# Expert work of an attention and mixture-of-experts kernel in blocks of 256 tokens in place of slots of 128

## The chip, the cores and the metric

The kernel runs on one core of one Trainium2 chip. The metric is the device time of one execution in microseconds (us); lower is better. The names of the profile are used for the engines: PE is TensorE (PEld its weight loads), DVE is VectorE, ACT is ScalarE, POOL is GpSimd and SP is SyncE, which here only issues DMAs.

## The reference

The input is x with 8 batches of 512 tokens and 128 features, all in float32. Cut to what matters:

```
xn = layernorm(x)
K, Q, V = split(xn @ W_KQV.T)                 # 16 heads of 8
Q, K = rope(Q), rope(K)
s = softmax(causal(Q K^T / sqrt(8))) V @ W_O.T

t = xn * rsqrt(mean(xn^2) + eps) * norm_scale
logits = t @ gate_w + gate_b                  # 8 experts
w = softmax over the 2 largest logits, 0 elsewhere
for each expert e:                            # first layer 128 -> 512, second 256 -> 128
    h = t @ w1[e] + b1[e];  g = min(h[::2], 7);  l = clip(h[1::2], -7, 7)
    acc += w[:, e] * ((g * sigmoid(1.702 g) * (l + 1)) @ w2[e] + b2[e])
out = x + s * silu(xn + acc)
```

The reference runs each expert over each token; the kernel runs each token only through its two experts.

## The kernel before

**Stages.** The kernel normalizes the 4,096 rows, computes the logits and, for each token, the two experts and the rows that its two copies take in a buffer sorted by expert (`route`, L750 to L786). Each expert starts at a multiple of 128 rows, so 8,192 copies fill at most NF = 72 slots of P = 128 rows (L55). The buffer `sorted_d` is zeroed by four DMAs, then 64 indirect DMAs of GpSimd (L552) scatter the rows. After the expert work 64 indirect DMAs (L566) gather the results, and the mixing writes the output.

**One hand-written order for all engines.** `timeline()` (L68) lays events into iterations of STEPS = 40 steps. In iteration i the attention of batch i is computed, and that of batch i+1 is prepared: in each step TensorE writes a bank of scores keys by queries (`score_keys_by_queries`, L956), ScalarE takes its exponential (L602), TensorE writes a bank of scores queries by keys of the next batch (L985, mask L994), and VectorE takes its row maxima (L794 to L799). TensorE may be two steps ahead of both readers. Every engine walks through the same list and handles the events that are its own, in order: `Q`, `V`, `OT`, `AT`, `WO` and `mT` (projections and transposes), `pv` (values by probabilities, L1029), `sel` (GpSimd sets the probabilities above the diagonal to zero, L520), `sum`, `rest`, `low` (GpSimd cuts float32 into three bfloat16 parts, L345 to L351). The parts of batch i+2 are written to memory in step 22 and come back as nine stack loads (L427) in step 25 and nine in step 39.

**Expert work** lies in iterations 1 to 5, 15 slots (`SLOTS`) an iteration. For slot n, which starts at step k:
- `xload`, five steps ahead: SyncE loads 64 KB of sorted rows into `xs` (L445).
- `wcopy`, k-1: ScalarE copies the expert's 840 columns of weights into `chosen` (L663), by an expert number read at run time.
- `F`, k: TensorE computes the second layer and its bias for slot n-LAG (L1089, L1091) and transposes the rows of slot n (L1094) into one PSUM bank; ScalarE copies the bank to `slot` (L670), and SyncE stores the result (`yout`, L448).
- `H`, k+2, and `H2`, first in k+3: the first layer in four matmuls of 128 columns, two in each step (L1101 and L1037), all into one bank. VectorE reads it in k+3: two instructions for `glu` (L860) and two for `lin` (L864).
- `tanh` and `lift`, k+4: ScalarE's tanh (L675); GpSimd adds a bias to each half of `lin` (L540) and multiplies by `glu` (L544).
- `glu`, k+6: VectorE forms the hidden activations (L874).

A float32 matmul is two passes on TensorE, so each of these matmuls is two loads and two matmuls in the trace. All matmuls of this and of the projections take their banks in turn from a ring of three (`RING`, `reader`, L327 and L330): a user waits until the reader of the third user before it is done. The slots keep XBUF = 6 loads, FBUF = 3 banks of copies, HBUF = 3 sets of activations and WBUF = 4 sets of weights.

## Time and profile before

| | us |
|---|---|
| median of 3 runs | 602.16 |
| lowest, highest | 599.84, 607.64 |
| span of the profiled execution | 599.5 |
| iterations 1 to 5 (with expert work) | 161.9 to 494.8 |
| iteration 6, iteration 7 and tail | 494.8 to 549.8, 549.8 to 599.5 |

The profile is of one execution. Its busy times count the time in which an engine has an instruction on record; matmuls are pipelined and their ends are modelled, so their recorded durations overlap, and the distance from one start to the next says more than a duration. The chain of work that ended last is followed back from the last instruction. A wait is idle time of an engine with what released it. Iterations are found by the exponentials, 40 in each.

### The profile page before, as it was taken

The page shows a single profiled execution, that of the slowest core. Times are in us where ns is not written, and L with a number is a line of the kernel's source. Part 1 is how long each engine was busy: PE and PEld are TensorE (multiplying, and loading weights), DVE is VectorE, ACT ScalarE, POOL GpSimd, SP SyncE. Part 2 cuts the span into 40 slices and gives each one's busy share as a digit, 9 for nine tenths or more (in the row PEclk, how much of TensorE's full clock was granted, in tenths as well). Part 3 has the DMA queues.
Part 4 walks back from the last instruction along what each step waited for, and adds up shares of the span by engine and source line. Part 5 has one row for each costly group of instructions (what it writes and reads, how often), then busy time and mean ns, then how long its engine had stood idle before and what let it go on. Part 6 is the DMA issues. An engine that isn't in the chain of part 4 may idle for free.

```text
span 599.5 us, 11897 instructions
## 1 busy us (share of the span) xinstructions
PE 504.7 (84%) x3957; PEld 317.9 (53%) x4010; DVE 467.5 (78%) x1199; ACT 354.1 (59%) x679; POOL 403.6 (67%) x513
## 2 busy tenths in 40 slices
PE   0480777988599999999999999999999998888974
PEld 0370222543275767766775767766675764433522
DVE  6949897787467988789887978789787985798654
ACT  0245010554475877677875867687875866455862
POOL 9349287777455967488665967487666957776750
PEclk9985755998799999999999999999999999799998
DMA  9957817317231344206221344206321336356562
GB/s 268 351 181 152 220 38 191 113 58 172 71 69 41 91 105 82 68 27 162 63 70 41 106 89 88 62 27 161 66 69 40 107 75 132 91 146 183 142 181 70
DMA packets 71815, 67.02 MB, mean 112 GB/s; under 512 B 9499, under 2 KB 63387, under 8 KB 69659
## 3 DMA queue, kind: packets, MB, share of 16 engines
q1 hardware_dynamic: 67659, 57.87, 36.7%
q0 software_dynamic: 4096, 8.40, 5.1%
q8 instruction: 32, 0.52, 0.4%
q14 instruction: 28, 0.23, 0.1%
HBM read 37.78 MB, written 28.45 MB: 110 GB/s over the span
## 4 chain that ended last, share of the span: by engine, by line
PE 41%; POOL 20%; DVE 15%; DMA 10%; issue 10%; SPq 3%; ACT 2%; DVEq 0%; POOLq 0%
POOL sorted_d L552 10%; PE bank L1029 8%; PE bank L985 6%; PE bank L1101 5%; PE bank L1089 4%; PE bank L1058 4%; PE bank L956 4%; DMA xs<-sorted_d 3%; DMA xall<-xn_d 3%; PE bank L1037 3%; PE bank L994 2%; DVE lin L864 2%; SPq L427 1%; POOL parts L351 1%; POOL qk L348 1%
## 5 line engine op out<-in xcount | busy, mean ns | idle before, releaser
L602 ACT ACTIVATE probs<-bank 128x512 f32<-128x512 f32 x320 | 189.3, 602 | 106.1 <-PE bank L966 65.3
L985 PE MATMUL bank<-ks,qs 96*128 96x512 bf16 (+3 forms) x512 | 132.2, 321 | 32.7 <-DVE expert L786 11.9
L540 POOL TENSOR_SCALAR lin<-lin,xall 128x128 f32<-128x128 f32 x144 | 90.1, 636 | 88.8 <-DVE lin L864 88.8
L796 DVE TENSOR_REDUCE rowmax<-bank 128x1 f32<-128x512 f32 x128 | 88.0, 687 | 33.1 <-PE bank L994 32.4
L956 PE MATMUL bank<-qs,ks 128*128 128x128 bf16 (+3 forms) x459 | 102.5, 294 | 3.2 <-ACT probs L602 1.9
L1029 PE MATMUL bank<-probs,vs 128*16 128x512 f32 (+3 forms) x1024 | 95.9, 449 | 2.3 <-ACT probs L602 0.7
L985 PEld LDWEIGHTS bank<-ks,qs 96*128 96x128 bf16 x512 | 46.4, 101 | 91.5 <-issue 32.3
L994 PE MATMUL bank<-mask,identb 128*128 128x256 bf16 (+1 forms) x320 | 85.7, 268 | 0.0
L798 DVE TENSOR_REDUCE rowmax<-bank 128x1 f32<-128x384 f32 x128 | 70.7, 552 | 16.8 <-PE bank L994 16.5
L552 POOL DMA_INDIRECT sorted_d<-xall,index x64 | 62.7, 980 | 19.1 <-issue 19.1
L663 ACT COPY xall<-weights 128x840 f32 x72 | 64.1, 890 | 6.0 <-DMA sorted_d<-xall,index 5.5
L520 POOL TENSOR_SCALAR_AFFINE_SELECT probs<-probs 128x384 f32<-128x384 f32 (+1 forms) x120 | 55.9, 498 | 10.6 <-ACT probs L602 10.6
L956 PEld LDWEIGHTS bank<-qs,ks 128*128 128x128 bf16 x512 | 45.0, 99 | 29.1 <-ACT probs L602 7.1
L566 POOL DMA_INDIRECT xall<-y_d,index x48 | 47.4, 988 | 14.5 <-issue 14.5
L544 POOL TENSOR_TENSOR lin<-lin,glu 128x256 f32<-128x256 f32 x72 | 52.5, 728 | 6.0
L794 DVE TENSOR_REDUCE rowmax<-bank 128x2 f32<-128x512 f32 x64 | 43.8, 684 | 13.3 <-PE bank L994 13.3
L670 ACT COPY slot<-bank 128x256 f32<-128x256 f32 (+1 forms) x75 | 27.5, 367 | 41.5 <-PE bank L1094 39.2
L864 DVE TENSOR_SCALAR lin<-bank,xall 128x128 f32<-128x128 f32 x144 | 51.9, 403 | 0.0
L1101 PE MATMUL bank<-slot,xall 128*128 128x128 f32 x288 | 47.2, 287 | 3.1 <-DVE lin L864 2.1
L1101 PEld LDWEIGHTS bank<-slot,xall 128*128 128x128 f32 x288 | 39.2, 191 | 16.4 <-issue 8.1
L1089 PE MATMUL bank<-xall,lin 128*128 128x128 f32 x288 | 45.8, 282 | 0.0
L1037 PE MATMUL bank<-slot,xall 128*128 128x128 f32 x288 | 43.7, 275 | 0.7
(165 smaller groups left out, 866.4 us busy)
## 6 DMA issues: line engine op xcount, KB each, us to landing
parts_d<-parts SPq DMA_DIRECT2D x8, 768.0 KB, 3.7
ks<-parts_d SPq DMA_DIRECT2D x96, 64.0 KB
sorted_d<-probs SPq DMA_DIRECT2D x4, 1152.0 KB, 8.6
xs<-sorted_d SPq DMA_DIRECT2D x72, 64.0 KB, 2.4
y_d<-slot SPq DMA_DIRECT2D x72, 64.0 KB, 1.5
xall<-in_x SPq DMA_DIRECT2D x16, 256.0 KB, 4.8
xp<-xnT_d SPq DMA_DIRECT2D x14, 256.0 KB, 4.9
qs<-parts_d SPq DMA_DIRECT2D x16, 192.0 KB
```

What stands on the lines that cost most here:

```text
L540: nc.gpsimd.tensor_scalar(lin[:, a % HBUF, at], lin[:, a % HBUF, at], chosen[:, a % WBUF, LIN_B + c:LIN_B + c + 1], None, ALU.add).then_in ...
L552: nc.gpsimd.indirect_dma_start(out=sorted_d, out_offset=bass.IndirectOffsetOnAxis(ap=index[:, s, t:t + 1], axis=0), in_=xall[:, t, :], in_ ...
L602: nc.scalar.activation(dst, src, ACT.Exp, scale=float(DH) ** -0.5).then_inc(exp_done, 1)
L663: nc.scalar.copy(chosen[:, a % WBUF, :], src).then_inc(weights_chosen, 1)
L796: ins = v.tensor_reduce(rowmax[:, 3, hd:hd + 1], src, AX.X, ALU.max)
L798: v.tensor_reduce(rowmax[:, 2, hd:hd + 1], src[:, 0:384], AX.X, ALU.max)
L956: ins = nc.tensor.matmul(out[:, col:col + w], ks[par][:, h, P * kt:P * (kt + 1)], qs[par][:, h, P * kt:S], start=(n == 0 or not by_pe), st ...
L985: nc.tensor.matmul(out[:, col:col + w], qs[par][0:MROW, h, P * qt:P * (qt + 1)], ks[par][0:MROW, h, 0:w], start=(n == 0), stop=False, skip ...
L994: nc.tensor.matmul(dst, identb[:, :], m, start=False, stop=True, skip_group_check=True).then_inc(s_ready, 1)
L1029: ins = nc.tensor.matmul(bank[32 * c:32 * c + VC, PV_BANK, P * kt:S], vs[:, kt, HG * g + c, :], probs[:, g % 2, c, PT_AT[kt]:PT_AT[kt] + w ...
L1089: nc.tensor.matmul(dst[:, Y_AT], hid[:, a % HBUF, P * c:P * (c + 1)], w[:, W2_AT + D * c:W2_AT + D * (c + 1)], start=(c == 0), stop=False)
L1101: nc.tensor.matmul(dst[:, P * c:P * (c + 1)], w[:, P * c:P * (c + 1)], slot[:, a % FBUF, X_AT], start=True, stop=True)
```

## The change

A block is TB = 256 tokens. NF becomes (8192 + 8 x 255) / 256, so 39 blocks. They are spread evenly over the 200 steps of iterations 1 to 5, one in about 4.9 steps, and LAG becomes 2. The first layer's matmuls have 256 columns, and its two halves lie in two users of the ring: `H` (the glu half, step k+2) and `L` (the linear half, first in step k+3); VectorE reads each in its own step (`glu_read`, `lin_read`). The second layer keeps its matmuls of 128 columns and is done for two tiles of 128 tokens, each with its bias; the rows are transposed in two tiles. The copies, tanh, the lift and the last product are twice as wide. `tanh` and `lift` move to k+5, `glu` to k+7, `xload` to six steps ahead. XBUF is 4 blocks, HBUF 2 and WBUF 3; the third gather buffer is laid over `xs`. `sorted_d` has 9,984 rows in place of 9,216 and is zeroed by six DMAs. The core of the diff:

```diff
-TANH_AT = 4
-LIFT_AT = 4
-GLU_AT = 6
+TANH_AT = 5
+LIFT_AT = 5
+GLU_AT = 7
-XLOAD_AHEAD = 5
+XLOAD_AHEAD = 6
-NF = (B * S * 2) // P + E
-LAG = 3
-XBUF, FBUF, HBUF, WBUF = 6, 3, LAG, LAG + 1
+TB = 2 * P
+NF = (B * S * 2 + E * (TB - 1)) // TB
+LAG = 2
+XBUF, FBUF, HBUF, WBUF = 4, 3, LAG, LAG + 1
...
-        i, k = 1 + n // SLOTS, (n % SLOTS) * STEPS // SLOTS
+        i, k = divmod(STEPS + n * FFN_ITERATIONS * STEPS // (NF + LAG), STEPS)
...
-            first(i, k + H_AT + 1, "H2", n)
+            first(i, k + H_AT + 1, "L", n)
...
-RING = ("Q", "V", "F", "H", "OT", "mT", "AT", "WO")
+RING = ("Q", "V", "F", "H", "L", "OT", "mT", "AT", "WO")
...
-                        sp.dma_start(xs[:, a % XBUF, :], sorted_d[a * P:(a + 1) * P, :]).then_inc(xs_in[a % XBUF], 16)
+                        sp.dma_start(xs[:, a % XBUF, :, :], sorted_d[a * TB:(a + 1) * TB, :].rearrange("(t p) d -> p t d", t=2)
+                                     ).then_inc(xs_in[a % XBUF], 16)
...
-                        pool.wait_ge(halves_read, 2 * (a + 1))
+                        pool.wait_ge(lin_read, a + 1)
+                        pool.wait_ge(glu_read, a + 1)
                         for c in range(2):
-                            at = slice(P * c, P * (c + 1))
+                            at = slice(TB * c, TB * (c + 1))
...
-                    elif name == "H2":
-                        src = ring_bank(("H", a))
-                        w = chosen[:, a % WBUF, :]
+                    elif name == "H":
+                        src, w = ring_bank((name, a)), chosen[:, a % WBUF, :]
                         dve.wait_ge(ready["H"], a + 1)
                         for c in range(2):
-                            ins = v.tensor_scalar(glu[:, a % HBUF, P * c:P * (c + 1)], src[:, P * c:P * (c + 1)],
-                                                  w[:, GLU_B + c:GLU_B + c + 1], LIMIT, ALU.add, ALU.min)
-                        ins.then_inc(halves_read, 1)
+                            at = slice(TB * c, TB * (c + 1))
+                            ins = v.tensor_scalar(glu[:, a % HBUF, at], src[:, at], w[:, GLU_B + c:GLU_B + c + 1], LIMIT,
+                                                  ALU.add, ALU.min)
+                        ins.then_inc(glu_read, 1)
+                    elif name == "L":
+                        src, w = ring_bank((name, a)), chosen[:, a % WBUF, :]
+                        dve.wait_ge(ready["L"], a + 1)
...
-                    elif name == "H2":
-
-                        w, dst = chosen[:, a % WBUF, :], ring_bank(("H", a))
-                        for c in range(2, 4):
-                            ins = nc.tensor.matmul(dst[:, P * c:P * (c + 1)], w[:, P * c:P * (c + 1)], slot[:, a % FBUF, X_AT],
-                                                   start=True, stop=True)
-                        ins.then_inc(ready["H"], 1)
...
-                            for c in range(2):
-                                nc.tensor.matmul(dst[:, Y_AT], hid[:, a % HBUF, P * c:P * (c + 1)],
-                                                 w[:, W2_AT + D * c:W2_AT + D * (c + 1)], start=(c == 0), stop=False)
-                            ins = nc.tensor.matmul(dst[:, Y_AT], ones3[:, :], w[:, B2_AT:B1_AT].bitcast(BF16), start=False, stop=True)
+                            for t in range(2):
+                                y = dst[:, TB + P * t:TB + P * (t + 1)]
+                                for c in range(2):
+                                    nc.tensor.matmul(y, hid[:, a % HBUF, TB * c + P * t:TB * c + P * (t + 1)],
+                                                     w[:, W2_AT + D * c:W2_AT + D * (c + 1)], start=(c == 0), stop=False)
+                                ins = nc.tensor.matmul(y, ones3[:, :], w[:, B2_AT:B1_AT].bitcast(BF16), start=False, stop=True)
...
-                    elif name == "H":
+                    elif name in ("H", "L"):
...
-                        w = chosen[:, a % WBUF, :]
+                        w, c0 = chosen[:, a % WBUF, :], 2 if name == "L" else 0
                         for c in range(2):
-                            nc.tensor.matmul(dst[:, P * c:P * (c + 1)], w[:, P * c:P * (c + 1)], slot[:, a % FBUF, X_AT],
-                                             start=True, stop=True)
-                        continue
+                            ins = nc.tensor.matmul(dst[:, TB * c:TB * (c + 1)], w[:, P * (c0 + c):P * (c0 + c + 1)], slot[:, a % FBUF, X_AT],
+                                                   start=True, stop=True)
```

## Rows read from the trace of the kernel before

**Rows 1.** Page, busy time, share of the span and instructions of each engine
```profile
PE 504.7 (84%) x3957; PEld 317.9 (53%) x4010; DVE 467.5 (78%) x1199; ACT 354.1 (59%) x679; POOL 403.6 (67%) x513
```

**Rows 2.** Busy time by stretch: length, PE, PEld, DVE, ACT, POOL, clock, DMA share, GB/s
```profile
229.20:296.10 66.90, 65.45 (x552) 46.35 (x559) 56.18 (x152) 49.81 (x97) 47.19 (x73) 1.00 0.33 80
...
494.80:549.80 55.00, 46.48 (x377) 23.85 (x383) 42.31 (x93) 29.51 (x53) 40.73 (x44) 0.94 0.53 129
```

**Rows 3.** The same for the exponentials (L602) alone: length, ACT busy (count), clock, DMA
```profile
161.90:229.20 67.30, 23.98 (x40) 0.97 0.32 77
...
363.50:416.70 53.20, 18.64 (x32) 1.00 0.33 82
296.10:350.60 54.50, 19.28 (x33) 1.00 0.35 84
```

**Rows 4.** Chain that ended last, iteration 2: start us, us, what
```profile
241.35 0.45 PE bank L1101 x4
...
242.29 0.44 PE bank L1037 x4
...
243.17 0.45 PE bank L1089 x4
...
243.68 0.12 PE bank L1094
...
247.33 0.89 PE bank L1058 x2
```

**Rows 5.** Longer pieces of that chain; a group of weight loads (busy us, mean ns)
```profile
236.55 0.64 PE bank L1101 x4
...
284.61 0.64 PE bank L1089 x4
...
L1101 PEld LDWEIGHTS bank<-slot,xall 128*128 128x128 f32 x120 | 16.3, 191 | 6.7 <-issue 3.4 <-DVE lin L864 2.6 <-DVE qk_sin L853 0.4
```

**Rows 6.** Waits of PE in iterations 2 and 3: total us, times, longest
```profile
PE bank L1101 <- DVE lin L864: 0.8, 2, 0.4
PE bank L1066 <- DVE msplit L820: 0.5, 2, 0.2
...
PE bank L1094 <- DMA xs<-sorted_d: 0.3, 1, 0.3
```

**Rows 7.** Groups by form in iterations 2 and 3: busy us, mean ns, idle before
```profile
L540 POOL TENSOR_SCALAR lin<-lin,xall 128x128 f32<-128x128 f32 x60 | 37.6, 637 | 33.8 <-DVE lin L864 33.8
L663 ACT COPY xall<-weights 128x840 f32 x31 | 27.6, 890 | 0.2
L544 POOL TENSOR_TENSOR lin<-lin,glu 128x256 f32<-128x256 f32 x31 | 22.6, 729 | 2.6
L796 DVE TENSOR_REDUCE rowmax<-bank 128x1 f32<-128x512 f32 x32 | 22.0, 687 | 5.3 <-PE bank L994 5.2
L864 DVE TENSOR_SCALAR lin<-bank,xall 128x128 f32<-128x128 f32 x60 | 21.6, 403 | 0.0
...
L860 DVE TENSOR_SCALAR glu<-bank,xall 128x128 f32<-128x128 f32 x60 | 18.1, 344 | 0.0
L798 DVE TENSOR_REDUCE rowmax<-bank 128x1 f32<-128x384 f32 x32 | 17.6, 551 | 4.4 <-PE bank L994 4.4
...
L874 DVE SCALAR_TENSOR_TENSOR lin<-tanh_g,lin 128x256 f32<-128x256 f32 x30 | 14.8, 495 | 0.0
```

**Rows 8.** Chain that ended last, iterations 3 and 4: start us, us, what
```profile
344.89 0.41 SPq L427
...
346.20 6.21 DMA xs<-sorted_d
...
412.49 0.30 SPq L427
```

**Rows 9.** A DVE group of the routing; the wait of PE before iteration 1
```profile
L785 DVE TENSOR_REDUCE o_sb<-probs 1x72 f32<-1x576 f32 x1 | 0.7, 741 | 0.0
...
PE bank L1094 <- ACT xall L663: 6.6, 1, 6.6
```

More of the change, by code:

```diff
@@ L231, in build @@
         xp = sb("xp", [P, S])
-        xs = sb("xs", [P, XBUF, D])
-        slot = sb("slot", [P, FBUF, 2 * P])
-        glu, lin, tanh_g = (sb(n, [P, HBUF, I]) for n in ("glu", "lin", "tanh_g"))
+        xs = sb("xs", [P, XBUF, 2, D])
+        slot = sb("slot", [P, FBUF, 2 * TB])
+        glu, lin, tanh_g = (sb(n, [P, HBUF, 2 * TB]) for n in ("glu", "lin", "tanh_g"))
         hid = lin
@@ L257, in build @@
         LOGIT_BANK, RANK_BANK = S_BANK
-        X_AT, Y_AT = slice(0, P), slice(P, 2 * P)
+        X_AT, Y_AT = slice(0, TB), slice(TB, 2 * TB)
         NE = NT * E
-        lg, oh1, oh2, sc1, sc2, posb = (t[:, n, :] for t in (glu, lin, tanh_g) for n in range(2))
+        lg, oh1, oh2, sc1, sc2, posb = (t[:, n, 0:NE] for t in (glu, lin, tanh_g) for n in range(2))
         tot, inc, cmpj = (actsT[:, 0:NE], actsT[:, NE:2 * NE], acts[:, 0:NE])
@@ L320, in build @@
         y_out = [sem(f"y_out{n}") for n in range(FBUF)]
-        slot_copied, halves_read, tanh_done, prod_done, hid_done, lin_biased = (sem(n) for n in (
-            "slot_copied", "halves_read", "tanh_done", "prod_done", "hid_done", "lin_biased"))
+        slot_copied, glu_read, lin_read, tanh_done, prod_done, hid_done = (sem(n) for n in (
+            "slot_copied", "glu_read", "lin_read", "tanh_done", "prod_done", "hid_done"))
+        lin_biased = sem("lin_biased")
         c_in, s_in, mix_step, mix_tanh, out_done = (sem(n) for n in ("c_in", "s_in", "mix_step", "mix_tanh", "out_done"))
         gathered = [sem(f"gathered{n}") for n in range(YBUF)]
-        reader = {"Q": (roped, 1), "V": (v_copied, 1), "F": (slot_copied, 1), "H": (halves_read, 2),
+        reader = {"Q": (roped, 1), "V": (v_copied, 1), "F": (slot_copied, 1), "H": (glu_read, 1), "L": (lin_read, 1),
                   "OT": (acts_done, 1), "mT": (mT_copied, 1), "AT": (aT_copied, 1), "WO": (s_copied, 1)}
@@ L370, in _ @@
             sp.wait_ge(zeroed, 1)
-            z_d = sorted_d.rearrange("(p q r) d -> q p (r d)", p=P, q=4)
-            for q in range(4):
+            z_d = sorted_d.rearrange("(p q r) d -> q p (r d)", p=P, q=ZERO_PARTS)
+            for q in range(ZERO_PARTS):
                 sp.dma_start(z_d[q], zero).then_inc(zero_rows, 16)
@@ L444, in _ @@
                         atleast(sp, ready["F"], a - XBUF + 1)
[L445 removed]
+                        sp.dma_start(xs[:, a % XBUF, :, :], sorted_d[a * TB:(a + 1) * TB, :].rearrange("(t p) d -> p t d", t=2)
+                                     ).then_inc(xs_in[a % XBUF], 16)
                     elif name == "yout":
                         sp.wait_ge(slot_copied, a + 1)
[L448 removed]
+                        sp.dma_start(y_d[(a - LAG) * TB:(a - LAG + 1) * TB, :].rearrange("(t p) d -> p t d", t=2),
+                                     slot[:, a % FBUF, Y_AT].rearrange("p (t d) -> p t d", t=2)).then_inc(y_out[a % FBUF], 16)
                     elif name == "WO" and a < B - 1:
@@ L499, in _ @@
             made(nc.gpsimd.iota(desc, pattern=[[-1, E]], base=E, channel_multiplier=0, allow_small_or_imprecise_dtypes=True))
-            made(nc.gpsimd.iota(jot, pattern=[[P, NT]], base=0, channel_multiplier=0, allow_small_or_imprecise_dtypes=True))
+            made(nc.gpsimd.iota(jot, pattern=[[TB, NT]], base=0, channel_multiplier=0, allow_small_or_imprecise_dtypes=True))
             made(nc.gpsimd.iota(tio, pattern=[[1, NF]], base=0, channel_multiplier=0, allow_small_or_imprecise_dtypes=True))
@@ L1109 @@
 SMALL_LOADS, STACK_LOADS = 10, 9
+ZERO_PARTS = 6
 CONSTS, STACK_SETS = 12, (3, 6)
```

35 lines of the change are left out of this document (17 added, 18 removed).

## Prediction

> **What bounds the kernel now.** I began with the busy times on the page of the profile: TensorE 84%, VectorE 78%, GpSimd 67%, ScalarE 59% [rows 1]. No share decides by itself, so the next view was the busy time by stage, with the borders put where each batch's 40 exponentials begin. The count of the exponential's line shows that a stretch is one iteration of 40 steps [rows 3]. Expert work runs in iterations 1 to 5, from 161.9 to 494.8 us, 332.9 us in all. An iteration there takes about 67 us and TensorE has a matmul on record in 65.5 of 66.9 us at the full clock (1.00, so 2.4 GHz), VectorE in 56.2; in the first iteration without expert work TensorE falls to 46.5 of 55.0 [rows 2]. As matmul ends are modelled, I checked this on the chain of work that ended last. In iteration 2 it is for long stretches nothing but TensorE pieces that begin where the one before ends: four passes of L1101 are 0.45 us, so 0.11 us a pass, and the next matmul stands right behind [rows 4]. The view of waits gives the other side: over iterations 2 and 3 (134.3 us) TensorE's named waits sum to 1.6 us [rows 6]. So in this stage TensorE's own stream is the limit; what the other engines wait there costs nothing. Outside the stage (scatter before, gather and mixing after) the change touches almost nothing.
>
> **The change, part by part.**
>
> *Matmul columns.* A slot of 128 tokens costs, from the chain [rows 4]: first layer 0.45 and 0.44 (L1101 and its other half L1037, four passes each), second layer 0.45, its bias the 0.06 us until the transpose, the transpose 0.12: 1.52 us. 72 slots are 109.4 us. In a block of 256 the first layer's eight passes are 256 columns wide. That width is not in the trace; it lies between 128 columns at 0.11 us and 512 at 0.445 us (L1058, two passes in 0.89 us) [rows 4]. These two are in proportion to the columns (4 x 0.11 = 0.44), so I take 0.2225 us: 1.78 us. The second layer keeps its 128-column shape, done twice: 1.02 us. Two transposes: 0.24 us. A block is 3.04 us, 39 are 118.6 us. That is +9.2 us: 39 blocks hold 9,984 rows where 72 slots held 9,216, and a fixed cost per pass, which would have paid for it, is not there.
>
> *Exposed weight loads.* What fewer groups do save is the start of a group. Some groups stand in the chain at 0.64 us and not 0.45 [rows 5]: 0.19 us in which the float32 weight load (mean 0.191 us [rows 5]) is not hidden. In iteration 2 the chain has 13 pieces of L1101, 8 of them at 0.61 us or more, and 13 of L1089, 4 of them; about 0.2 us a slot, 14.4 us in all. A block has three such groups and as many places behind attention work where the load is bare. I take 0.25 us a block, 9.8 us: -4.6 us. Bounds: 0.10 us (3.9 us in all, -10.5) and 0.45 us (two bare loads of three and the second tile, +3.1).
>
> The Trainium skill ("TensorE: Matmul & The Clock Gate", section "Back-to-back issue gap") says that in a stream of load and matmul pairs the spacing is set by both operations. The trace agrees only so far that a load is as long as a narrow pass: in rows 4 passes of 128 columns already run at a quarter of one of 512.
>
> *The other engines.* VectorE: a slot's records are 2 x 0.344 + 2 x 0.403 + 0.495 = 1.99 us; 128 more columns cost 0.136 us (L796 against L798), and twice that for the last, so a block is 0.96 + 1.08 + 0.77 = 2.81 us, and all blocks 33.7 us less of records [rows 7]. ScalarE: 33 fewer weight copies of 0.89 us are 29.4 us less [rows 7]. Both lie beside the TensorE stream and are priced at what TensorE waits for today: 1.6 us in 134.3 is 4.0 us in the stage [rows 6]. I take -2 us (0 to -4.0). Were that cover gone, the whole 30 us would count; that is the first rival. GpSimd: the lift of a slot is 2 x 0.637 + 0.729 = 2.0 us; wider forms are not in the trace, so a block's lift lies between no more (2.0) and twice (4.0 us) [rows 7]. Twice would be 156 us in place of 144, beside others; I take 3 us, hidden, since the product is asked for only at step k+7 and the linear half is read at k+3: four steps, 6.7 us. The memset and iota changes lie in the idle start: 0.
>
> *First-layer order.* VectorE now reads the first half in step k+2, ahead of that step's row maximum, and the second in k+3. TensorE may be two steps ahead of the maxima, and a wait of VectorE costs nothing while it has 10 us of slack an iteration [rows 2]: 0 (second rival below). The ring carries three users per 256 tokens in place of four.
>
> *Loads.* SyncE's queue is in order. In the steps that follow the cut of a batch it waits for parts, then issues nine stack loads, and only then what is listed at step 25 and later. In iteration 3 the last of these ends at about 345.3 us; an xs load issued at 346.20 lands 6.2 us later, behind their data, and TensorE waits 0.3 to 0.5 us [rows 8, 6]. After: the block starts of iteration 4 are at steps 1, 6, ... 31, 36, and the load for step 31 is listed at 25, behind the stack loads. It is issued at about 412.8 [rows 8], lands 6.2 us on at 419.0, and step 31 (32nd exponential) is reached by 416.7 [rows 3]: 2.3 us late. In iteration 3 the block at step 32 is reached about 350.6 and its load lands about 351.5: 0.9 us. Together +3.2 us; bounds 0 and +8, as 128 KB lands later than 64 KB. Half as many loads and stores relieve the queue elsewhere, where nobody waits.
>
> *Start of the stage.* All of TensorE stands for 6.6 us at 155 us until the last scatter is in and weights are copied [rows 9]. That stays; the first load is twice as large (+0.5 us, 0 to 2). On the routing chain, for which TensorE waits, two instructions on one partition shrink from 576 elements (0.74 us each, L785 [rows 9]) to 312, about 0.3 us each: -0.6 us. Zeroing moves 8% more bytes, in six transfers, with over 30 us until the first scatter: 0.
>
> **Sum.** 9.2 - 4.6 - 2 + 3.2 + 0.5 - 0.6 = +5.7 us on the profiled span of 599.5 us: 605.2. The median of the runs shown is 2.7 us above that span, but its fastest run is 0.3 us above, and it has only three; between the two I predict **606 us**.
>
> **Rivals.**
> 1. *TensorE is not the limit, or its loads are.* If each first-layer pass were paced by its load, 264 fewer passes of 0.11 us give -29 us; if VectorE or ScalarE paced the iterations, their relief gives about the same: some 577 us. Busy VectorE chain pieces at the iteration borders speak for it, the proportional passes and 1.6 us of waits against it. Half an effect gives 588. Chance 0.08. The Trainium skill ("Perfetto Trace Analysis", "Identifying the Most-Contended Engine") calls matmul busy time a bad metric and weight-load busy time a good one; by that TensorE would have room, at 46.4 of 66.9 us in iteration 2 [rows 2], and this rival's 577 us would follow. The chain's pieces without gaps speak against that here.
> 2. *Slower by a new wait.* GpSimd is in order, and a longer lift stands ahead of the causal selects and the cut of the next batch; a select gates value matmuls two steps (3.3 us) later. Today 2.0 us of lift and about 1.4 us of selects fit just; with 4.0 us they are 2 us late whenever a lift has begun first. 20 such places and 15 cut operations at half of that are +15 to +18 us: 622 us. It decides from a lift of about 3.5 us. The same size comes out if VectorE, at the first half of a block, holds up the row maxima by 0.4 us at each of 39 blocks. Chance 0.17.
> 3. *The load is hidden, and so nothing costs:* the groups' starts shrink as in the lower bound and no load is late: 599 us. Chance 0.20.
>
> My own sum has 0.55 (its own range 600 to 612). A measurement of this kernel can tell about 2% from no change, so 590 to 614 us is no change. Faster by over 2% is rival 1: 0.08. Slower is rival 2 and a tail of the sum: 0.20. Within: 0.72. The range, 8 in 10, goes from 595 (lower bounds, 599.5 + 9.2 - 10.5 - 4.0 - 0.6 = 593.6, plus 2.7 for the median, and 1 us below that) to 618 (upper bounds short of all at once).
>
> **What would show it.** TensorE busy in iterations 1 to 5 stays above 95% of the time; a 256-column first-layer pass follows the last by 0.21 to 0.22 us; VectorE and ScalarE lose about 30 us each of busy time while the span stays. A wait of TensorE on xs of 1 to 3 us should stand near step 31 of iterations 3 and 4. A lift of over 3.5 us, with value matmuls waiting for selects, would show rival 2. A stage of 310 us would show that I took the wrong engine for the limit.

## The result, and the profile of the changed kernel

The changed kernel takes 626.1 us (median of 5 runs, 623.17 to 630.59) where the kernel before takes 602.16: a ratio of 1.037, 95% interval 1.032 to 1.041. That is 24 us slower, above the upper end of my range (618) and 20 us above the predicted time. The profiled execution of after is the slowest of its runs (630.59, span 628.8), and that of before is its fastest (span 599.5), so the difference of the two traces, 29.3 us, is some 5 us more than that of the medians.

The page of after, its busy times and then the granted clock in 40 slices (the second clock line is that of the kernel before):

```profile
PE 521.8 (83%) x3782; PEld 311.3 (50%) x3782; DVE 463.8 (74%) x1034; ACT 327.7 (52%) x579; POOL 387.1 (62%) x414
...
PEclk9975756999699999989999999989899899799997
```
```profile
PEclk9985755998799999999999999999999999799998
```

Against [rows 1], ScalarE has lost 26 us of busy time, VectorE only 4, and TensorE has gained 17 with fewer instructions (53 of the 512 matmuls of L956 have no record in the trace of before, so some 3 us of its TensorE time are missing in the stage alone). In the middle of the span, where the clock before was full in every slice, there are now slices that are not.

The next view is the busy time by iteration, with the borders at each 40th exponential as in [rows 2, 3] (length, PE, PEld, DVE, ACT, POOL, clock, DMA share, GB/s):

```profile
161.30:232.60 71.30, 68.77 (x502) 44.49 (x503) 53.08 (x111) 44.51 (x77) 40.75 (x48) 0.95 0.32 78
232.60:304.70 72.10, 68.13 (x509) 44.85 (x508) 56.92 (x117) 44.40 (x77) 44.95 (x52) 0.98 0.32 72
304.70:376.20 71.50, 68.16 (x514) 44.83 (x513) 55.81 (x119) 43.57 (x77) 45.42 (x54) 1.00 0.32 79
376.20:454.80 78.60, 72.18 (x515) 45.82 (x514) 54.47 (x118) 44.88 (x77) 42.92 (x52) 0.93 0.30 69
454.80:525.20 70.40, 65.06 (x489) 40.69 (x487) 52.72 (x109) 41.03 (x72) 38.61 (x47) 0.98 0.30 71
sum 363.90, PE 342.30 PEld 220.69 DVE 272.99 ACT 218.39 POOL 212.66; mean PE 68.46 PEld 44.14 DVE 54.60 ACT 43.68 POOL 42.53
```

The stage of expert work grew from 332.9 to 363.9 us, by 31.0; all else shrank by 1.7. In iteration 2, [rows 2] against the second line, both TensorE's busy time (+2.7) and its idle time (1.45 to 3.97 us) grew; iteration 4 is the worst. TensorE's waits in the stage tell what it stood for (us in total, times, longest):

```profile
PE bank L1096 <- DMA xs<-sorted_d: 10.5, 2, 7.3
PE bank L991 <- DVE rowmax L800: 7.9, 4, 3.8
PE bank L991 <- DVE rowmax L803: 3.3, 3, 2.1
PE bank L1103 <- issue: 3.0, 5, 1.2
PE bank L1065 <- DVE msplit L824: 2.5, 2, 1.7
```

L991 is the score matmul that needs a bank whose row maxima VectorE has taken (L985 before). No wait of this kind is in [rows 6]. The 7.3 us on xs are the start of the stage, 6.6 before [rows 9]; the other 3.2 are in iteration 4. L1065 is a transpose behind VectorE's splitting of the row maxima (`msplit`).

**Where the row maxima become late.** VectorE's last product (L880) has two inputs in SBUF. Ordinarily it takes 0.68 us. Here it is twice in iteration 2 and once in iteration 5, with GpSimd's piece of the cut beside it; the two rows at 344 and 345 us are told of further down (the timeline of after, without the rows between: start us, us, engine and line, and in brackets the idle time before it):

```profile
262.23 2.35 POOL L347 TENSOR_TENSOR qk<-qk,qk_sin 128x1024 f32<-128x1024 f32 x1 [0.36 <-DVE qk_sin L857]
262.66 2.47 DVE L880 SCALAR_TENSOR_TENSOR lin<-tanh_g,lin 128x512 f32<-128x512 f32 x1
...
265.99 2.14 POOL L350 TENSOR_TENSOR qk<-qk,parts 128x1024 f32<-128x1024 f32 x1 [1.41 <-DVE glu L863]
266.43 0.98 DVE L871 TENSOR_SCALAR lin<-bank,xall 128x256 f32<-128x256 f32 x2
...
272.56 2.68 DVE L880 SCALAR_TENSOR_TENSOR lin<-tanh_g,lin 128x512 f32<-128x512 f32 x1
272.56 2.13 POOL L353 TENSOR_TENSOR parts<-qk,parts 128x1024 bf16<-128x1024 f32 x1
...
275.16 0.86 DVE L863 TENSOR_SCALAR glu<-bank,xall 128x256 f32<-128x256 f32 x2
...
275.95 0.68 DVE L800 TENSOR_REDUCE rowmax<-bank 128x1 f32<-128x512 f32 x1
...
276.68 0.39 PE L991 MATMUL bank<-ks,qs 96*128 96x512 bf16 x1 [2.67 <-DVE rowmax L800]
...
344.19 2.14 POOL L353 TENSOR_TENSOR parts<-qk,parts 128x1024 bf16<-128x1024 f32 x1
...
345.22 1.15 DVE L818 TENSOR_SCALAR msplit<-rowmax 128x32 bf16<-128x32 f32 x1
...
490.24 2.12 POOL L350 TENSOR_TENSOR qk<-qk,parts 128x1024 f32<-128x1024 f32 x1
490.39 2.52 DVE L880 SCALAR_TENSOR_TENSOR lin<-tanh_g,lin 128x512 f32<-128x512 f32 x1 [2.40 <-POOL lin L548]
...
494.35 0.39 PE L991 MATMUL bank<-ks,qs 96*128 96x256 bf16 x2 [3.78 <-DVE rowmax L800]
```

Each product ends 0.55 us after the GpSimd instruction does (262.23 + 2.35 = 264.58, against 265.13; 490.24 + 2.12 = 492.36, against 492.91). The linear half's reads (L871), which take one input from PSUM, take their usual 0.98 us for two beside the same kind of instruction. Six of the 39 products are so prolonged (2.35 to 2.68 us, 15.0 in all where six ordinary ones are 4.1). Behind the product in VectorE's order stand the reads of the next block and the row maxima, and TensorE waits for those: at 272.56 the product starts, at 275.95 the row maximum, and at 276.68 the matmul that TensorE had waited 2.67 us for. Five of the six long products are followed in this way by a gap of TensorE of 0.96 to 3.78 us, 10.8 us together. The Trainium skill ("SBUF — State Buffer", section "Who interferes with whom") says that a VectorE instruction with two SBUF inputs contends with a GpSimd instruction that reads SBUF, and that one with at most one such input does not, outside its 2-port modes. The product and the linear half's reads agree.

The product isn't the only instruction that is held. The small instructions that split the row maxima (L818 to L824, 32 elements, two in the rows above) take 0.2 to 0.4 us as a rule, but four of them in the stage take 1.13 to 2.07 us beside GpSimd. Each of these ends 0.04 or 0.05 us after the GpSimd instruction in its way. L818 in the rows above ends at 346.37, and TensorE's longest wait for L824, 1.7 us, follows it. L818 reads one float32 input from SBUF and writes bfloat16; in which mode it runs no run here shows. The counts of long products below leave all these out.

**What a gap costs besides itself.** The granted clock in stretches behind gaps of TensorE (the same view by stretch as above, here of after):

```profile
277.20:280.60 3.40, 3.40 (x18) 1.97 (x18) 1.59 (x4) 1.11 (x2) 2.89 (x3) 0.50 0.53 155
...
417.20:420.40 3.20, 3.20 (x19) 2.22 (x21) 3.06 (x7) 1.58 (x4) 3.12 (x4) 0.50 0.00 0
...
437.60:444.40 6.80, 6.26 (x27) 1.78 (x28) 2.05 (x4) 1.78 (x3) 0.00 (x0) 0.50 0.16 45
...
495.60:499.00 3.40, 3.40 (x19) 2.04 (x22) 3.26 (x8) 1.84 (x5) 3.32 (x4) 0.51 0.13 39
```

Ahead of these TensorE had stood for 2.67 us at 274.0, for 1.16 us at 410.1 and 2.08 us at 414.3, for 3.18 us at 435.0 (the late xs) and for 3.78 us at 490.6. A clock of 0.50 is 1.2 GHz in place of 2.4. A gap doesn't always bring this: the one near 274 recurs in e4 and e7 below (2.67 and 2.64 us) with the full clock behind it. In the stage TensorE ran 3.7 us at the half clock before and 23.7 us after. Added up over the stage, in us ("half clock" is time, and is part of both others):

| | stage | TensorE busy | TensorE idle | half clock | products over 1.2 us |
|---|---|---|---|---|---|
| before | 332.9 | 324.7 | 8.2 | 3.7 | 0 of 72 |
| after | 363.9 | 342.3 | 21.6 | 23.7 | 6 of 39 |

As recorded, the 31.0 us are 17.6 of busy and 13.4 of idle time. But 3.1 of the 8.2 us of idle time before are 39 short gaps behind L994, each where a matmul of L956 has no record. With these filled in, before is busy for 327.8 us and idle for 5.1, and the 31.0 us are 14.5 of busy and 16.5 of idle time. Work done in 20 us more at half the clock takes about 10 us less at the full one; that estimate leaves some 5 of the 14.5 for more columns. The profiled run of after is also its slowest: e7 below, which keeps this schedule, has 14.8 us at half clock in its fastest run, and its second wait on xs is 0.7 us and not 3.2. Which of these are causes is for the experiments.

### The profile page after: what moved, and what is told of

It reads as the page before. It is cut to its first block, busy times and chain, and to the rows that moved or that the text cites. A ratio compares the mean times of both kernels' runs of the same rounds, so it can differ in the third digit from the quotient of the medians.

```text
span 628.8 us, 10847 instructions
## 1 busy us (share of the span) xinstructions
PE 521.8 (83%) x3782; PEld 311.3 (50%) x3782; DVE 463.8 (74%) x1034; ACT 327.7 (52%) x579; POOL 387.1 (62%) x414
## 4 chain that ended last, share of the span: by engine, by line
PE 42%; POOL 22%; DVE 15%; issue 10%; DMA 8%; ACT 2%; SPq 1%; DVEq 0%; POOLq 0%; ACTq 0%
POOL sorted_d L556 10%; PE bank L1035 8%; PE bank L1103 7%; PE bank L991 6%; PE bank L962 5%; PE bank L1090 5%; PE bank L1057 3%; DMA xall<-xn_d 3%; DVE lin L880 2%; PE bank L1000 2%; POOL lin L545 2%; DMA xs<-sorted_d 2%; POOL probs L524 2%; POOL qk L347 1%; POOL lin L548 1%
## 5 line engine op out<-in xcount | busy, mean ns | idle before, releaser
L991 PE MATMUL bank<-ks,qs 96*128 96x512 bf16 (+3 forms) x512 | 133.3, 323 | 43.0 <-DVE rowmax L800 11.1
L962 PE MATMUL bank<-qs,ks 128*128 128x512 bf16 (+3 forms) x512 | 123.4, 304 | 2.4 <-DVE rowmax L798 1.2
L524 POOL TENSOR_SCALAR_AFFINE_SELECT probs<-probs 128x384 f32<-128x384 f32 (+1 forms) x120 | 59.5, 527 | 98.4 <-ACT probs L606 98.4
L800 DVE TENSOR_REDUCE rowmax<-bank 128x1 f32<-128x512 f32 x128 | 87.8, 686 | 40.2 <-PE bank L1000 39.7
L991 PEld LDWEIGHTS bank<-ks,qs 96*128 96x128 bf16 x512 | 45.6, 100 | 117.1 <-issue 38.2
L545 POOL TENSOR_SCALAR lin<-lin,xall 128x256 f32<-128x256 f32 x78 | 72.6, 942 | 46.7 <-DVE lin L871 46.5
L1103 PE MATMUL bank<-slot,xall 128*128 128x256 f32 x312 | 82.9, 389 | 3.0 <-issue 3.0
L1103 PEld LDWEIGHTS bank<-slot,xall 128*128 128x128 f32 x312 | 56.3, 191 | 17.2 <-issue 11.5
L570 POOL DMA_INDIRECT xall<-y_d,index x48 | 47.1, 982 | 14.5 <-issue 14.5
L548 POOL TENSOR_TENSOR lin<-lin,glu 128x512 f32<-128x512 f32 x39 | 49.7, 1274 | 3.3
L1090 PEld LDWEIGHTS bank<-xall,lin 128*128 128x128 f32 x312 | 43.6, 198 | 8.1 <-issue 7.0
L880 DVE SCALAR_TENSOR_TENSOR lin<-tanh_g,lin 128x512 f32<-128x512 f32 x39 | 38.4, 986 | 6.7 <-POOL lin L548 6.7
L863 DVE TENSOR_SCALAR glu<-bank,xall 128x256 f32<-128x256 f32 x78 | 34.0, 476 | 11.9 <-PE bank L1103 11.9
L1000 PEld LDWEIGHTS bank<-mask,identb 128*128 128x128 bf16 x320 | 32.9, 103 | 16.7 <-issue 4.9
```

What stands on the lines that cost most here:

```text
L524: nc.gpsimd.affine_select(out=blk, in_=blk, compare_op=ALU.is_ge, fill=0.0, base=0, pattern=[[0, blk.shape[1]], [1, P]], channel_multiplie ...
L545: nc.gpsimd.tensor_scalar(lin[:, a % HBUF, at], lin[:, a % HBUF, at], chosen[:, a % WBUF, LIN_B + c:LIN_B + c + 1], None, ALU.add).then_in ...
L800: ins = v.tensor_reduce(rowmax[:, 3, hd:hd + 1], src, AX.X, ALU.max)
L962: ins = nc.tensor.matmul(out[:, col:col + w], ks[par][:, h, P * kt:P * (kt + 1)], qs[par][:, h, P * kt:S], start=(n == 0 or not by_pe), st ...
L991: nc.tensor.matmul(out[:, col:col + w], qs[par][0:MROW, h, P * qt:P * (qt + 1)], ks[par][0:MROW, h, 0:w], start=(n == 0), stop=False, skip ...
L1000: nc.tensor.matmul(dst, identb[:, :], m, start=False, stop=True, skip_group_check=True).then_inc(s_ready, 1)
```

## The experiments

My theory after the traces: (a) VectorE's product meets GpSimd's cut and the row maxima come late; (b) one late xs load; both followed by half clock; (c) 8% more rows' columns. The rivals: the row reads of VectorE come too early (rival 2 as predicted), the lift is late, the 256-column passes or their loads cost more than thought, or only the positions of the work are bad. Ratios are against the kernel before, with 95% intervals; one per cent is 6 us. Two such ratios differ clearly only from about 0.8% on.

**e2: the cut on VectorE, after; e6: the same, before.** `CUT_BY_DVE` gives the cuts of batches 2 to 7 to VectorE (it had that of batch 2): 15 instructions leave GpSimd and join VectorE's order. The cuts of batches 0 and 1 stay on GpSimd, ahead of the stage, so in the stage nothing of 1024 elements is left there for a product to meet.

```diff
-CUT_BY_DVE = (2,)
+CUT_BY_DVE = (2, 3, 4, 5, 6, 7)
```

> The changed kernel, the three float32 cut operations of batches 3 to 7 moved from GpSimd to VectorE. Theory A: six of the 39 last products of a block (L880) take 2.35 to 2.68 us in place of 0.68, as each meets a cut operation of GpSimd, and TensorE waits for the row maxima behind them and then runs at half clock. Without them 10 to 15 us go: 611 to 616 us. Theory B (the coarser blocks alone let TensorE run dry, whatever GpSimd does): no gain, and with 3.7 us more VectorE work a batch 626 to 635 us.

> Control: the kernel before with the same cut operations on VectorE. Its last products are 256 wide and met GpSimd for 0.6 us at most, so theory A expects no gain: 602 to 606 us (0 to +3 from VectorE's 3.7 us more a batch). If the cut on VectorE is simply a better kernel whatever the block, it gains here as well what it gained there, about 10 us: 592 us.

e2: 618.14 us, 1.019 [1.013, 1.026], 8 us by the medians and 1.7% by the ratios faster than after, although VectorE has 15 instructions of 1.2 to 1.4 us more. I had expected 10 to 15 us. e6: 611.63 us, 1.0125 [1.005, 1.020]: the same edit makes the kernel before slower, by more than the 0 to 3 us of the expectation, and why isn't shown. So it isn't a better kernel in general that gains; it is the changed one that is relieved. The product's group in the two (busy us, mean ns, then the idle time before it), first after, then e2:

```profile
L880 DVE SCALAR_TENSOR_TENSOR lin<-tanh_g,lin 128x512 f32<-128x512 f32 x39 | 38.4, 986 | 6.7 <-POOL lin L548 6.7
```
```profile
L880 DVE SCALAR_TENSOR_TENSOR lin<-tanh_g,lin 128x512 f32<-128x512 f32 x39 | 27.6, 707 | 3.3 <-POOL lin L548 3.1
```

and e2's waits in the stage:

```profile
PE bank L1096 <- DMA xs<-sorted_d: 9.2, 2, 7.0
PE bank L991 <- DVE rowmax L803: 3.4, 5, 1.4
...
PE bank L991 <- DVE rowmax L800: 2.1, 5, 0.7
```

The wait for L800 fell from 7.9 to 2.1 us and its longest from 3.8 to 0.7; the late xs load stayed. Half clock went from 23.7 to 7.2 us.

**e4: tokens fetched 8 steps ahead, not 6; e5: with e2's cut too.**

```diff
-XLOAD_AHEAD = 6
+XLOAD_AHEAD = 8
```

> The changed kernel with its row loads eight steps ahead in place of six, so that the load for step 31 of iteration 4 is issued ahead of the stack loads. Theory A: the one wait of 3.2 us goes, and with it 6.8 us at half clock: 3 to 6 us less, 620 to 623 us. If the wait has no such cost behind it: 623 us; if something else is late there anyway: 626 us.

> The changed kernel with both edits at once: cut operations of batches 3 to 7 on VectorE, row loads eight steps ahead. Theory A (three separate costs: meetings with GpSimd, a late load, 9 us of columns) wants the gains to add: 618.1 - 3.5 = 614 to 615 us, of which 9 us over the kernel before are the columns, the rest smaller waits. If the late load was only a sign of the same trouble, the gain of 3.5 us is not there a second time: 618 us.

e4: 622.64 us, 1.030 [1.024, 1.036]; e5: 613.69 us, 1.014 [1.008, 1.020]. e4's waits:

```profile
PE bank L991 <- DVE rowmax L800: 7.9, 4, 3.8
PE bank L1096 <- DMA xs<-sorted_d: 6.9, 1, 6.9
PE bank L991 <- DVE rowmax L803: 3.3, 3, 2.1
```

Only the start's wait on xs is left, iteration 4 went from 78.6 to 70.9 us, and the waits for maxima are to the tenth those of after. The medians differ by 3.5 us only; the trace of after is of its slowest run. The two edits take away different things, and their gains very nearly add: 0.7% for the load, 1.7% for the cut, 2.3% for both. The load's gain (0.7%, and 0.6% from e2 to e5) is within the noise each time; it points the same way twice, and the wait is gone in both traces.

**e13 and e14: GpSimd's cut in four or two instructions, e4's load.** This keeps all work where it is and shortens only what a product can be held by.

```diff
-                engine.tensor_tensor(qk[:, :, :], qk[:, :, :], qk_sin[:, :, :], ALU.add).then_inc(qk_sum, 1)
+                for q in range(4):
+                    c, at = q * 256 // S, slice(q * 256 % S, q * 256 % S + 256)
+                    ins = engine.tensor_tensor(qk[:, c, at], qk[:, c, at], qk_sin[:, c, at], ALU.add)
+                ins.then_inc(qk_sum, 1)
```

(and the two subtractions in the same way; halves of 512 in e14)

> The changed kernel with row loads eight steps ahead (622.6 us), each cut operation on GpSimd done as four of 256 elements in place of one of 1024; nothing moves to VectorE. Theory A: a product that meets a cut waits for the end of the one instruction that runs, so for up to 0.7 us in place of 2.1: the products above 1.2 us go or nearly so, and with them 9 to 14 us: 609 to 614 us. If VectorE has to wait for the whole cut, or the meetings are only a sign of a late lift: 622 us or more, as four instructions cost GpSimd 0.8 us more than one.

> As the last run with two instructions of 512 in place of four of 256. Theory A: half the wait is left, 1.1 to 1.7 us a product in place of 2.35 to 2.68, and about half the gain: 615 to 619 us.

e13: 615.95 us, 1.019 [1.014, 1.023]; e14: 616.2 us, 1.020 [1.015, 1.025]; both 6 to 7 us faster than e4 (1.030), with no GpSimd work taken away. For e13 I had expected 609 to 614 us. The product and one group of the cut in e13:

```profile
L889 DVE SCALAR_TENSOR_TENSOR lin<-tanh_g,lin 128x512 f32<-128x512 f32 x39 | 29.6, 759 | 11.2 <-POOL lin L557 11.0
...
L355 POOL TENSOR_TENSOR qk<-qk,parts 128x256 f32<-128x256 f32 x28 | 19.2, 717 | 3.6 <-ACT parts L644 3.6
```

GpSimd even spends more time (four of 0.717 us are 2.9 against 2.13 for one of 1024 elements, L350), and the kernel is faster. The longest product is 1.07 us in e13, and 1.56 in e14, where five are still over 1.2 us; so the gain isn't in proportion to the length of the products. From e4 to e13 TensorE's waits for row maxima fall from 11.5 to 3.9 us, and each of the five iterations is shorter, by 0.6 to 2.5 us. That is the strongest evidence for (a), since only single GpSimd instructions were made shorter. Its weak side is that mere shifts of work move the kernel as much (e11 and e15 below).

**e16: quarters in the kernel before.**

> Control: the kernel before with cut operations in quarters. It has no product above 1.2 us, some of 1.05 where 0.41 is the rule, so theory A gives 0 to 3 us: 600 to 604 us. If quarters help any kernel by as much as they help the blocks: 590 to 595 us.

609.64 us, 1.009 [1.006, 1.012]: no gain there, but a small loss, where 0 to 3 us of gain were expected. Its stage is 334.2 us, against 332.9, and 3.3 us were lost ahead of the stage. Before, no product was over 1.05 us, so there was little to win. But five of its 72 products are 1.05 us and not 0.42, one an iteration, each beside the end of the cut's last piece (L351): the meetings were there, only short.

**e3: the product a step later.**

```diff
-GLU_AT = 7
+GLU_AT = 8
```

> The changed kernel with the last product of a block one step later (k+8). Theory A: other pairs meet; the waits of VectorE for the lifted half (6.7 us) go and at least half of the long products: 615 to 620 us. Theory B: 626 us, unchanged.

A miss. 627.77 us, 1.035 [1.028, 1.041], no gain, though fewer products met the cut (4 over 1.2 us). The product was now late for the second layer, which is done two blocks on:

```profile
PE bank L1090 <- DVE lin L880: 14.3, 20, 2.1
```

So a product at k+8 has no slack on that side: with LAG 2 and blocks 4.9 steps apart, a second layer at k+9 or k+10 of its block stands right behind the product.

**e9, e10, e11: the lift, or the preparation of the next batch, moved by a step, all with e4's load.** The lift's step is e9. e10 (12) and e11 (10) move with the cut all that hangs on `q0`: the load for the projections, the four `Q`, the splitting and the store of the parts.

```diff
-LIFT_AT = 5
+LIFT_AT = 4
...
-        q0 = 11 if i >= 0 else 1
+        q0 = 12 if i >= 0 else 1
```

> The changed kernel with row loads eight steps ahead (622.6 us so far) and the lift one step earlier in GpSimd's order (k+4), so ahead of the causal selects of that step. Theory A: VectorE waits for the lift in several of the six meetings and starts its last product just as GpSimd goes on to a cut operation; with the lift sooner, two to four of the six products above 1.2 us go and 4 to 9 us with them: 614 to 619 us. If the lift isn't what sets the moment: six long products and 622 us.

> The changed kernel with row loads eight steps ahead, and the whole preparation of the next batch (Q, cut, parts) one step later, cut still on GpSimd. Theory A: the time follows the number of last products that meet a cut operation, 2 to 3 us each; another number than six moves it by that, no more work anywhere. Theory B: 622 us, as all amounts of work are the same.

> As the last run, one step earlier in place of later. Same expectations: by theory A the time follows the number of last products above 1.2 us, 2 to 3 us each; by theory B 622 us.

e9: 626.09 us, 1.033 [1.027, 1.038], slower than e4 if anything, products over 1.2 us still six: a miss. In 28 of e4's 39 blocks the lift already starts within 0.2 us of the end of the linear half's read (35 in e9), so there was little to bring forward, and TensorE waited 4.2 us for selects, a wait that neither e4 nor after has. That the lift now stood ahead of them is the likely reason, though not shown. e10: 627.47 us, 1.037 [1.032, 1.042], seven long products. e11: 616.4 us, 1.019 [1.014, 1.023], four long products, half clock 5.5 us. With the preparation two steps (some 3.5 us) apart the kernel differs by 1.8%. The times follow the number of long products, but as more than the cut was moved, they don't show that it is the cause.

**e15: quarters and a step earlier together** (e13's and e11's edits).

> Quarters, and the preparation of the next batch one step earlier (616.4 us with whole cuts and four long products). Theory A: the same end as with quarters alone, 608 to 613 us, as position no longer matters much. Best version of the blocks so far, if so.

A miss: 624.3 us, 1.033 [1.026, 1.040], slower than either alone, with one product over 1.2 us (1.22) and 16.6 us at half clock. So the number of long products doesn't set the time alone; where the work falls in the steps matters by other waits too, which this case leaves open.

**e7: each 256-column matmul as two of 128; e8: e5 with VectorE's read of the first half in step k+3.** e7 has twice the passes and weight loads in the first layer; e8 undoes what rival 2 blamed: VectorE's branch for `H` moves into that for `L`, ahead of the linear half.

```diff
-                            ins = nc.tensor.matmul(dst[:, TB * c:TB * (c + 1)], w[:, P * (c0 + c):P * (c0 + c + 1)], slot[:, a % FBUF, X_AT],
-                                                   start=True, stop=True)
+                            for t in range(2):
+                                ins = nc.tensor.matmul(dst[:, TB * c + P * t:TB * c + P * (t + 1)], w[:, P * (c0 + c):P * (c0 + c + 1)],
+                                                       slot[:, a % FBUF, P * t:P * (t + 1)], start=True, stop=True)
```

> The changed kernel with each 256-column first-layer matmul done as two of 128 columns: 312 more passes, the same columns. If a pass is paced by its columns (theory A: 0.11 us for 128, 0.216 us for 256), nothing changes: 624 to 629 us. If passes or weight loads are paced singly, 312 more of them cost up to 312 x 0.11 = 34 us: 640 to 660 us.

> As the run with both edits, and VectorE reads the first half of the first layer in step k+3 with the second, behind the row maximum of k+2, as the kernel before does. If VectorE's idle 12 us ahead of the first half hold up the row maxima (theory B's part), 2 to 5 us less than with both edits: 610 to 613 us. If not: the same, 614 us, or 1 to 3 us more for the longer burst in one step.

e7: 625.23 us, 1.036 [1.030, 1.042], after itself is 1.037. Its page has 312 loads more:

```profile
PE 519.7 (84%) x4094; PEld 328.3 (53%) x4094; DVE 462.2 (74%) x1034; ACT 327.8 (53%) x579; POOL 387.8 (62%) x414
```

A pass of 128 columns follows the last by 0.112 us there, one of 256 by 0.215 us in after. TensorE is paced by columns and not by passes or loads, as predicted; any price of the width is within the noise of 0.8%. e8: 613.04 us, 1.014 [1.009, 1.020], e5 again: within the noise the reads' order costs nothing there. It wasn't tried on after itself.

**e1 and e17: the kernel before with 78 slots,** as many rows as 39 blocks hold, spread evenly and zeroed in six parts. e17 also has the load 8 steps ahead and the product asked for at k+5. That is a step earlier than in e1 (k+6), where the expectation says two steps later: it describes another edit than the one that ran.

```diff
-NF = (B * S * 2) // P + E
+NF = (B * S * 2) // P + E + 6
...
-        i, k = 1 + n // SLOTS, (n % SLOTS) * STEPS // SLOTS
+        i, k = divmod(STEPS + n * 5 * STEPS // (NF + LAG), STEPS)
```

> The kernel before with 78 slots of 128 in place of 72, spread evenly: the same 9,984 rows as 39 blocks, in the old shape. If more rows are what costs 9 us of TensorE (theory A, part 1), this is 602 + 6 x 1.52 = 611 us. If rows cost nothing and the block's shape alone is slow, 602 to 604 us.

> The kernel before with 78 slots of 128 in place of 72 (as many rows as 39 blocks hold), the slots spread evenly over the stage, the slot's tokens fetched eight slots ahead and the second layer's product asked for two steps later than in the first such run, whose waits for that product and for the tokens hid what the rows cost. If the rows cost TensorE columns and little else: 6 slots at 1.52 us, about +9 us, a ratio near 1.015. If the schedule around them (closer slots, later products) is what costs: over +20 us again, and the waits of the first such run come back in the list of TensorE's waits.

e1: 645.32 us, 1.064 [1.057, 1.070], where 611 were expected; e17: 633.58 us, 1.048 [1.040, 1.057]. Neither prices the rows, since both raised waits of their own. First e1's from 161 to 525 us, then e17's, then e17's product:

```profile
PE bank L1094 <- DMA xs<-sorted_d: 16.1, 5, 6.9
PE bank L1089 <- DVE lin L874: 14.6, 14, 2.6
```
```profile
PE bank L1101 <- DVE lin L864: 14.4, 10, 4.4
...
L874 DVE SCALAR_TENSOR_TENSOR lin<-tanh_g,lin 128x256 f32<-128x256 f32 x78 | 48.8, 625 | 15.2 <-POOL lin L544 13.9 <-ACT tanh_g L675 0.8
```

What they do show: the same rows in the old slots, spread by the same rule, are no better than in blocks (1.048 and 1.064 against 1.037). And in e17, where the product is due right after the lift, nine narrow products are over 1.2 us and the mean is 625 ns, against 499 for all 72 of the kernel before: the meeting is not peculiar to the width of 512.

**e12 and e18: blocks without most of their columns on TensorE.** In three blocks of e5 (e12), and in nine of e13 (e18), the first layer is short bfloat16 matmuls on other data and the second layer its bias alone, so that these blocks' rows aren't computed; the other engines do all they did.

```diff
+                            if a in SKIP:
+                                ins = nc.tensor.matmul(dst[:, TB * c:TB * (c + 1)], identb[:, :], mask2[:, :, :].rearrange("p k q -> p (k q)"),
+                                                       start=True, stop=True)
+                                continue
```

> The run with both edits (613.7 us), leaving out most TensorE columns of three of the 39 blocks (6, 19 and 32): their eight first-layer passes of 256 float32 columns are four bfloat16 ones, and their second layer is the bias alone. All other work stays. If the stage is bound by TensorE's columns, 3 x (4 x 0.43 - 4 x 0.11 + 8 x 0.109) = 6.5 us go: 607 us. If the limit lies in waits on others, 0 to 2 us: 612 to 614 us.

> The kernel after with tokens fetched eight blocks ahead and the cut's GpSimd instructions in quarters (e13), and in nine of the 39 blocks most of TensorE's columns left out, so that those blocks' output isn't computed; VectorE, ScalarE and GpSimd do for them what they did. If TensorE's columns set the stage: 9 x 2.16 = -19 us against e13, a median near 596. If the other engines hold as much of the stage as the run with three short blocks showed: about half, -9 us, near 606, with TensorE's waits for the row maxima and the selects grown by the rest. If TensorE isn't what holds it: no change, 616.

e12: 610.54 us, 1.008 [1.005, 1.011], 3.1 us faster than e5 where 6.5 were expected, which is within the noise. e18: 607.24 us, 1.004 [1.000, 1.008] against e13's 1.019: 9 us where 19 were expected. The stage of e13, then of e18:

```profile
163.60:510.60 347.00, 335.06 (x2521) 218.01 (x2521) 261.15 (x570) 216.92 (x375) 220.18 (x294) 0.99 0.32 77
```
```profile
164.20:501.80 337.60, 316.49 (x2413) 198.50 (x2413) 261.33 (x570) 216.51 (x374) 220.76 (x294) 0.99 0.33 79
```

TensorE's busy time fell by 18.6 us and the stage by 9.4; its idle time rose by 9.2, from 11.9 to 21.1. So of what the columns took, half is given back as waits of TensorE. What these columns cost when added wasn't measured free of other waits.

## Why the prediction was wrong

**The steps that failed.**

- *"The other engines", -2 us.* This is the step that misses most. I costed VectorE's product at 0.77 us from its narrow form [rows 7], expected some 30 us less of busy time on VectorE and on ScalarE, and took a small gain from that. ScalarE lost 26 us; VectorE lost 2.8 us in the stage (275.8 to 273.0). The product alone is 0.68 us, but its mean is 986 ns, since six times it was held until a GpSimd instruction of 1024 elements had ended. These are 11 us on VectorE, in six places, just where cut, lift and row maxima are close; the splitting of the maxima, held as well, grew by 9 us of records (7.9 to 16.9). The rest of the miss is that I added up records, which overlap: those of the block's three lines fell by 26 us, their busy time by 12. The experiment that takes the meetings with the cut away gives back 1.7% (e2), the one that shortens them 1.1% (7 us, e13 against e4). The sign stood in the trace of before, in a row that I didn't read: the product's mean of 495 ns [rows 7] holds single ones of 1.05 us, beside the end of a cut.
- *The lift, "hidden".* Its length was priced well: two of 0.942 and one of 1.274 us, with their overlap 3.1 us, against the 3 I took. But GpSimd's place in the order was weighed, in rival 2, only for selects and cuts that come late. The product follows the end of the lift, and so stands beside whatever GpSimd does next; where that is a piece of the cut, it is held.
- *The late load at 3.2 us, and every wait at its own length.* No term of the sum had the clock in it. In the trace of after 20 us more were spent at half clock, of which 3 at the start of the stage; that is about 10 us of TensorE's time by estimate, in its slowest run (11 us more, so about half of that, in e7's fastest). e5, with both edits, has 4.2 us at half clock.

**Steps that held.** The columns and the group starts, in sum. The distance from the start of each expert group to the start of the next matmul prices them, with e5 against before, where the clock is nearly the same:

| us in the stage | before | e5 | change | predicted |
|---|---|---|---|---|
| at the shortest distance of each group | 107.4 | 114.6 | +7.2 | +9.2 |
| above the shortest | 10.9 | 7.6 | -3.3 | -4.6 |
| together | 118.3 | 122.2 | +3.9 | +4.6 |

Four passes of L1103 take 0.861 us at the shortest, so 0.215 us a pass where I took 0.2225. As a check, TensorE's whole busy time in e5 is 333.7 us, 5.9 more than before with the missing records filled in. So the starts did give something back, between 1 and 3 us. One reading was loose: a weight load of 0.191 us [rows 5] is longer than a narrow pass of 0.11 us, not as long, and is hidden all the same but at the start of some groups. The xs load for step 31 of iteration 4: after's chain of work has it,

```profile
429.44 0.32 SPq L429
429.76 0.04 issue
429.80 8.29 DMA xs<-sorted_d
438.10 0.04 issue
438.14 0.69 PE bank L1096 x2
```

issued right behind the last stack load, as worked out from [rows 8]. It landed in 8.29 us, not 6.21, and TensorE waited 3.18 us where I had 2.3 (0.7 in e7). What I left out came behind: 6.8 us at half clock. Its whole price, by e4, is 3.5 us by the medians (0.7%, within the noise), against the 3.2 I took for two places; the one in iteration 3 did not come. That the price agrees is luck, as one of the two places is missing. The start of the stage was 7.3 us in place of 6.6, my +0.5.

**The rivals.** Rival 1 fell: TensorE's time went up with its columns, e7's extra loads cost nothing, and 26 us of relief on ScalarE are nowhere in the span. But its grain of truth is e18: without columns, only half comes off, so other engines are close behind TensorE. Rival 2 had nearly the size (622) and the right engines, but another mechanism: not the selects (no such wait is among after's longest), not the reads of the first half (e8, tried where the cut had left GpSimd). It put GpSimd's order as the danger and did not ask what shares a resource with it. I gave it 0.17, and 0.20 to slower; both too low for a schedule in which each engine's spare time had been fitted to a fixed pattern of 15 slots an iteration.

**What adds up, and what doesn't.** From 1.037: load 0.7%, meetings 1.7% (with the cut moved, which itself costs VectorE something), and 1.4%, 8 us, are left in e5. In its trace the stage is 11.9 us longer than before: 5.9 of TensorE's busy time, of which the expert groups are 3.9, and 6.0 of idle time. Waits for row maxima are 6.0 us there; before, none stands in the list. So about half of what is left is the rows, and half is waits. That is an inference from two traces: e18 says that columns are worth half when removed, and e1 and e17 could not isolate them. What raises the waits that are left stays open: the new positions of the work (e10, e11 and e15 differ by up to 2%), or the smaller number of buffers (LAG, HBUF and WBUF are one less, if of twice the tokens), which no run varied. No version tried is faster than the kernel before.

## What to carry to other kernels

Before you widen an instruction of VectorE with two SBUF inputs, or move it, list which long GpSimd instructions can run beside it; where they can meet, make those shorter (halves gave what quarters gave here), not only fewer. Look for single long ones in the trace you have: a mean that is well above the median is the sign. In a kernel whose limiting engine never idles, price a stall of some microseconds at its length plus what the lower clock takes after it, and ask of each relief of a non-limiting engine who is now behind whom. When instructions are merged and padding grows, count the rows first: only a fixed cost per instruction or group on the limiting engine can pay for them, and here it paid back 3.3 of 7.2 us.

## What the runs showed of the hardware that I had not expected

- A VectorE product of 512 elements with both inputs in SBUF, started while GpSimd runs a two-input instruction, ended about 0.55 us after it: 2.35 to 2.68 us in place of 0.68 beside instructions of 2.1 to 2.35 us, up to 1.56 beside halves and 1.07 beside quarters. One of 256 elements ended 0.28 us after it. A one-input select of GpSimd held it too, to 0.91 to 0.94 us.
- GpSimd is held in the same way: a quarter of the cut that starts in a product takes 1.11 us in place of 0.67, a select of 384 columns 0.97 in place of 0.52, and in e2, where the cut is on VectorE, one product of the lift takes 2.00 us in place of 1.27.
- Small VectorE instructions are held as long as large ones: 32 elements took up to 2.07 us beside L353, where 0.2 to 0.4 is usual.
- Gaps of 2.1 to 3.8 us on TensorE were followed by 3.2 to 6.8 us at half clock in after, but not each time: one of 2.67 us was so followed in after, and its like in e4 (2.67) and e7 (2.64) was not.
- GpSimd's two-input instruction in float32 has a small fixed part: the medians are 0.667 us for 256 columns (L355 in e13), 1.158 for 512 (L355 in e14) and 2.13 for 1024 (L350). Two halves are about 0.2 us more than the whole, four quarters 0.5. The means (0.717 and 1.253 us) are higher, as some are held by a product.
